# A recommendation tower on one core: layer 2 with samples on the partitions, layer 3 on VectorE, one store at the end, another order of small loads

## The chip, the core and the metric

The kernel runs on one core of one Trainium2 chip. Its engines are TensorE (PE in the profile, with PEld for its weight loads), VectorE (DVE), ScalarE (ACT), GpSimd (POOL) and SyncE (SP, whose queue issues most DMAs). They run side by side and wait for one another by semaphores. The metric is the device time of one execution in microseconds, the median of the timed runs.

## What is computed

```python
e = jnp.stack([tbl_0[ids[:, 0]], ..., tbl_25[ids[:, 25]]], axis=1)     # 1024 samples x 26 fields x 32
x1 = einsum('bik,bjk,hij->bhk', e, e, W1) + b1                         # 128 maps
x2 = einsum('bik,bjk,hij->bhk', x1, e, W2) + b2                        # 128 maps
z = sum(concatenate([x1, x2], axis=1), axis=-1)                        # 1024 x 256
h = maximum(concatenate([z, dense_ctx], axis=1) @ W_top1 + b_top1, 0)  # 272 -> 512
h = maximum(h @ W_top2 + b_top2, 0)                                    # 512 -> 256
y = h @ W_top3                                                         # 256 -> 1
```

All inputs and the output (1024 x 1) are fp32.

## The kernel before

The 1024 samples are eight tiles of 128. The program writes out each engine's instructions in order, with explicit semaphores; there is no scheduler. What stands earlier on an engine goes first, and a wait holds all that is behind it there.

*Set-up.* SP loads the ids, W1, W2, b1 and b2, the 16 rows of W_top1 that belong to the dense inputs (`w_dense`, L309), and six small tables (`parts`). PE runs warm-up matmuls (`warm_up`, L630, counts in `WARM_UP`), transposes the ids and spreads them (L649), repeats the dense weights onto 80 partitions (L656, which waits for `w_dense`), transposes the dense inputs in fp32 (L662) and W2 (L671), and multiplies W2 with a symmetrised W1 (`CIN`, L682). DVE symmetrises W1 (`w1_sym`), makes the one-hot rows of tile 0 (L529), splits the tables in bf16 parts (L511), folds the CIN result (`fold`, L372) and then makes tile 0. ACT drains each PE result from PSUM (L826). `zero_blocks` (L832) has ACT clear two of the four `block_e` buffers. PE turns the folded result into the weights of the third moments (`cubic_weights`, L734 to L746).

*Ring.* Four PSUM banks (`ring`) take PE's results in turn. Fill number n goes to bank n mod 4, and PE waits until ACT has drained fill n - 4. The numbers (`half_fill`, `layer1_fill`) count all fills of the program.

*Tiles.* POOL gathers the 20 fields with large tables by indirect DMA, 20 issues a tile, two tiles ahead (L364). The other six fields come from PE: `pick_rows` multiplies one-hot rows with the table parts, fifty matmuls; the last ten go into a corner of `h2_bank`. DVE adds the parts (`add_parts`, L536), transposes the fields (L543) and makes pair products (L552, L575), in two halves (`make_tile`). ACT copies the fields into block diagonals (`diagonals_au`, eight instructions, L861; `diagonals_t`, four, L868). PE's loop for tile k is: first half of the moments (L720), layer 1 of tile k-1 (L768 to L773), second half of the moments, layer 2 of tile k-1 (L783), the picks of tile k+1 (L705), the sums of tile k (L754 to L758) and layer 3 of tile k-1 (L792). ACT's loop is: diagonals of tile k, z of tile k-1 (L894), the copy of y of tile k-2 (L914), the moments' drains (L878 to L888) with layer 1 between them (L901), and layer 2 of tile k-1 with bias and relu (L907). PE's first half of moments waits for all twelve diagonals of the tile and for DVE's products.

Layer 2 keeps its 256 outputs on the partitions, in two groups of 128, each from four matmuls; layer 3 is two matmuls with one output row; y is stored tile by tile (`store`, L326).

Of the kernel before, what the change touches and what calls it, by code (L numbers as in the profile page):

```python
# [13 lines left out]
def build_tower(nc, dense, ids, tables, w_top1, b_top1, w_top2, b_top2, w_top3, w1, b1, w2, b2, out, gram_rows):  # L14
# [5 lines left out]
    P = 128  # L20
# [72 lines left out]
    with ExitStack() as ctx:  # L93
# [43 lines left out]
        wt3 = sb("wt3", [P, C2])  # L137
# [3 lines left out]
        acts = sb("acts", [P, C1 + C2, P])  # L141
        h1_sb, h2_sb = acts[:, 0:C1, :], acts[:, C1:C1 + C2, :]
        cross = acts[:].rearrange("p c b -> p (c b)")[:, 0:GT * N_AU]
        assert GT * N_AU <= (C1 + C2) * P
# [15 lines left out]
        y_sb = sb("y_sb", [1, 2, P])  # L160
# [3 lines left out]
        bias2 = sb("bias2", [P, C2])  # L164
# [8 lines left out]
        def picked_at(x):  # L173

            if x < NX - 1:
                return hot_p[:, x * PARTS * K:(x + 1) * PARTS * K]
            return h2_bank[:, (C2 + 1) * P:(C2 + 1) * P + PARTS * K]

# [6 lines left out]
        HIGH = 1  # L185

# [14 lines left out]


# [7 lines left out]
        y_out = [sem(f"y_out{slot}") for slot in range(2)]  # L210
# [8 lines left out]
        dense_parts, w_ready, w_left = sem("dense_parts"), sem("w_ready"), sem("w_left")  # L219

        w_repeated = sem("w_repeated")
        ring_full, z_full, h2_full, y_full = sem("ring_full"), sem("z_full"), sem("h2_full"), sem("y_full")
# [4 lines left out]
        z_ready, h2_ready, y_ready = sem("z_ready"), sem("h2_ready"), sem("y_ready")  # L227
# [12 lines left out]
        F_CIN_A, F_CIN_U, F_CW = F_CIN + GA // 2, F_CIN + GA, F_CIN + len(CIN)  # L240
        F_M0 = F_CW + -(-NV // 4)
        HALF = 6
        F_T1 = F_M0 + 2 * HALF
        PER_TILE = 2 * HALF + C1
# [5 lines left out]
        def layer1_fill(k):  # L250
            return F_T1 + k * PER_TILE + (HALF if k < TILES - 1 else 0)

# [20 lines left out]
        WARM_UP = (8, 2, 2, 10)  # L273
# [29 lines left out]
        def _(sp):  # L303
            sp.dma_start(ids_all[:], ids.rearrange("(t p) f -> p t f", p=P)).then_inc(ids_in, 16)
            sp.dma_start(w1_raw, w1.rearrange("h i j -> h (i j)")).then_inc(w1_in, 16)
# [3 lines left out]
            sp.dma_start(w_dense, w_top1[2 * P:2 * P + DC, :]).then_inc(w_dense_in, 16)  # L309
# [8 lines left out]
            with nc.allow_non_contiguous_dma(reason="small vectors onto the partitions"):  # L318
                sp.dma_start(wt3[:], w_top3.rearrange("(c p) a -> p (c a)", p=P)).then_inc(mlp_in, 16)
                sp.dma_start(bias1[:], b_top1.rearrange("(c p) -> p c", p=P)).then_inc(mlp_in, 16)  # L320
                sp.dma_start(bias2[:], b_top2.rearrange("(c p) -> p c", p=P)).then_inc(mlp_in, 16)
            rows = gram_rows.rearrange("i l b -> (i l) b")
            singles = rows[0:GT * T0, :].rearrange("(t s) b -> s t b", s=T0)
            def store(k):
                sp.wait_ge(y_ready, k + 1)
                sp.dma_start(out[batch(k), :].rearrange("b a -> a b"), y_sb[:, k % 2, :]).then_inc(y_out[k % 2], 16)  # L326
# [658 lines left out]
```

## Time and profile before

| | |
|---|---|
| median of 3 runs | 263.16 us (262.48 to 264.62) |
| the profiled execution, device time | 264.25 us |
| its span on the core | 262.4 us |
| PE, PE weight loads, DVE, ACT, POOL busy | 97%, 95%, 77%, 67%, 61% of the span |
| the chain that ended last, by engine | PE 89%, ACT 6%, DMA 3% |

A matmul in fp32 shows as two records, a transpose in fp32 or a matmul in bf16 as one. PE matmuls are pipelined, so the time of a group is read from its start to the next group's start, not from the mean of its records. "Idle before" is the time in which an engine had nothing running, with the engine that ended it behind an arrow.

### The profile page before, as it was taken

Reading aid. Unit: us, or ns where it says so; the run is one execution under the profiler, and the core shown is the slowest. Engines: PE = TensorE matmul, PEld = TensorE weight load, DVE = VectorE, ACT = ScalarE, POOL = GpSimd, SP = SyncE. Lnnn points to the kernel's source line nnn. Section 1 sums busy time; section 2 is a strip of 40 time slices with the busy share of each in tenths; the row PEclk is TensorE's granted clock in tenths of the full one; section 3 lists DMA queues with packets and bytes.
Section 4 is the critical chain, followed back from the end, with each engine's and each line's share of the span. In section 5 each row is a group of like instructions: output and inputs, shape, how many; then the busy total and the mean of one; then the engine's idle time right before and its main releaser. Section 6 shows DMA issues by size and latency. Waiting matters only on the chain.

```text
span 262.4 us, 6389 instructions
## 1 busy us (share of the span) xinstructions
PE 255.4 (97%) x2622; PEld 248.0 (95%) x2622; DVE 201.6 (77%) x406; ACT 175.6 (67%) x403; POOL 159.3 (61%) x168
## 2 busy tenths in 40 slices
PE   7798999999999999999999999999999999999996
PEld 7488999999999999999999999999999999999995
DVE  6588799998999999949993999399939993950000
ACT  4387527989676866776677667766777677766513
POOL 4778887777777777777777777777777710000000
PEclk9679999999999999999999999999999999999999
DMA  7660000002600240014002500240024001000000
GB/s 229 184 164 16 8 13 15 17 11 48 149 13 15 50 63 13 15 38 77 15 13 38 74 16 16 38 73 13 16 41 73 15 5 23 4 3 0 16 12 0
DMA packets 18171, 10.77 MB, mean 41 GB/s; under 512 B 6678, under 2 KB 17616, under 8 KB 18016
## 3 DMA queue, kind: packets, MB, share of 16 engines
q1 hardware_dynamic: 11984, 7.69, 11.0%
q0 software_dynamic: 5120, 2.63, 8.3%
q8 instruction: 20, 0.33, 0.5%
q10 hardware_dynamic: 1040, 0.07, 0.3%
q14 instruction: 7, 0.06, 0.1%
HBM read 9.69 MB, written 0.68 MB: 40 GB/s over the span
## 4 chain that ended last, share of the span: by engine, by line
PE 89%; ACT 6%; DMA 3%; SPq 1%; issue 1%
PE ring L720 35%; PE z_bank L754 21%; PE h_bank L783 6%; PE hot_p L705 5%; PE ring L682 3%; PE ring L771 3%; DMA acts<-in_W_top_dram 3%; PE ring L773 3%; ACT block_e L861 2%; PE h_bank L792 2%; PE ring L746 2%; PE ring L768 1%; PE ring L662 1%; PE h_bank L705 1%; ACT early L826 1%; PE ring L734 1%
## 5 line engine op out<-in xcount | busy, mean ns | idle before, releaser
L364 POOL DMA_INDIRECT rows_e<-in_tbl_dram,ids_all x160 | 158.5, 991 | 50.9 <-issue 48.1
L720 PEld LDWEIGHTS ring<-block_e,pairs 128*80 128x80 f32 (+1 forms) x1024 | 95.8, 172 | 1.7 <-issue 1.3
L720 PE MATMUL ring<-block_e,pairs 128*80 128x44 f32 (+1 forms) x1024 | 96.8, 260 | 0.2 <-ACT early L878 0.2
L552 DVE TENSOR_TENSOR pairs<-emb_p,emb_t 128x512 f32<-128x512 f32 (+1 forms) x48 | 63.1, 1343 | 0.3
L754 PE MATMUL z_bank<-early,cubic_w 128*128 128x128 f32 x496 | 57.1, 276 | 0.0
L754 PEld LDWEIGHTS z_bank<-early,cubic_w 128*128 128x128 f32 x496 | 56.0, 192 | 0.0
L878 ACT ACTIVATE early<-ring 128x432 f32<-128x432 f32 x64 | 33.7, 530 | 16.3 <-PE ring L720 15.3
L861 ACT ACTIVATE block_e<-emb_t 32x256 f32<-32x256 f32 x64 | 41.9, 654 | 1.4
L529 DVE TENSOR_SCALAR cin<-cin,row_f 125x768 bf16<-125x768 f32 (+1 forms) x60 | 32.1, 618 | 0.2
L884 ACT ACTIVATE early<-ring 64x160 f32<-64x160 f32 x64 | 19.0, 296 | 17.9 <-PE ring L720 17.5
L552 DVE TENSOR_TENSOR pairs<-hot_p,emb_t 128x800 f32<-128x800 f32 (+1 forms) x32 | 28.0, 920 | 0.3
L536 DVE TENSOR_REDUCE rows_e<-hot_p 128x64 f32<-128x192 f32 (+1 forms) x16 | 5.8, 403 | 19.9 <-PE h_bank L705 19.9
L868 ACT ACTIVATE block_e<-emb_t 32x160 f32<-32x160 f32 x32 | 15.4, 481 | 1.5 <-DVE emb_t L543 0.8
L783 PE MATMUL h_bank<-acts,wt 128*128 128x128 f32 x128 | 16.2, 280 | 0.0
L543 DVE STREAM_TRANSPOSE emb_t<-rows_e 128x256 f32<-128x256 f32 (+3 forms) x48 | 15.4, 345 | 1.0
L894 ACT ACTIVATE z_sb<-z_bank,bias_z 128x128 f32<-128x128 f32 x8 | 2.9, 367 | 18.4 <-PE z_bank L758 18.4
L783 PEld LDWEIGHTS h_bank<-acts,wt 128*128 128x128 f32 x128 | 15.0, 192 | 0.0
L771 PE MATMUL ring<-z_sb,wt 128*128 128x128 f32 x64 | 14.0, 301 | 0.0
L888 ACT ACTIVATE early<-ring 16x320 f32<-16x320 f32 x32 | 13.7, 428 | 0.4
L705 PE MATMUL hot_p<-parts,cin 125*128 125x96 bf16 x280 | 13.3, 204 | 0.0
L705 PEld LDWEIGHTS hot_p<-parts,cin 125*128 125x128 bf16 x280 | 12.9, 97 | 0.1
L901 ACT ACTIVATE acts<-ring,bias 128x128 f32<-128x128 f32 x32 | 10.6, 366 | 3.1 <-PE ring L773 2.9
(110 smaller groups left out, 283.0 us busy)
## 6 DMA issues: line engine op xcount, KB each, us to landing
rows_e<-in_tbl_dram,ids_all POOLq DMA_INDIRECT x160, 2.3
cin<-gram_rows SPq DMA_DIRECT2D x6, 375.0 KB
cubic_w<-in_L_rec_W_dram SPq DMA_DIRECT2D x1, 1664.0 KB, 7.4
wt<-in_W_top_dram SPq DMA_DIRECT2D x2, 512.0 KB, 3.8
parts<-in_tbl_dram SPq DMA_DIRECT2D x6, 125.0 KB
gram_rows<-early SPq DMA_DIRECT2D x8, 80.0 KB
gram<-gram_rows SPq DMA_DIRECT2D x8, 56.0 KB
early<-in_L_rec_W_dram SPq DMA_DIRECT2D x1, 338.0 KB, 3.6
```

The source lines that it names most:

```text
L364: nc.gpsimd.indirect_dma_start(out=rows_e[:, k % 2, f * K:(f + 1) * K], out_offset=None, in_=tables[f], in_offset=bass.IndirectOffsetOnAxi ...
L529: nc.vector.tensor_scalar(dst[:, at:at + n * P], src[:, (j * NX + x) * P:(j * NX + x + n) * P], row_f[:, c:c + 1], None, ALU.is_equal).the ...
L543: nc.vector.transpose(dst, rows_e[:, k % 2, f * K:(f + n) * K]).then_inc(emb_ready, 1)
L552: nc.vector.tensor_tensor(dst, in0, in1, ALU.mult).then_inc(pairs_ready, 1)
L705: mm = nc.tensor.matmul(picked_at(x), hot[:, at:at + P], view(upper, chunk_at(x, c) * K * 2 + BIG, [N_CHUNKS * K * 2, PARTS], [2, K]), sta ...
L720: mm = nc.tensor.matmul(bank[0:rows, to:to + Q * cols], pairs[:, u, b, r0:r0 + rows], view(block_flat[u], b * Q * QS + f0, [QS, Q], [1, co ...
L754: mm = nc.tensor.matmul(z2_bank[:, 0:P], cubic_w[:, c, :], rhs, start=(c == 0), stop=(c == NV - 1))
L771: nc.tensor.matmul(bank[:, 0:P], wt1[:, 1, cols], z_sb[:, 1, :], start=False, stop=False)
L783: mm = nc.tensor.matmul(h2_bank[:, m * P:(m + 1) * P], wt2[:, c, m * P:(m + 1) * P], h1_sb[:, c, :], start=(c == 0), stop=(c == C1 - 1))
L861: nc.scalar.activation(view(block_flat[k % 2 * 2 + h][lanes], q * QS + 1, [Q * QS, UB], [GA, 2], [1, GA]), view(emb[lanes], h * UB, [1, UB ...
L878: nc.scalar.activation(view(m1, at, to, [P, L1], blocks), view(bank[:], 0, [L1, Q], [1, L1], [Q * L1, nb]), ACT.Copy).then_inc(drained, 1)
L884: nc.scalar.activation(view(m2[odd * N_AU:(odd + 1) * N_AU], at, to, [P, NC2], blocks), view(bank[low], odd, [L2, Q], [2, NC2], [Q * L2, n ...
```

## The change

Layer 2 puts samples on the partitions: h1 is the stationary operand, W_top2 moves, four matmuls of 256 columns. Bias, relu and layer 3 become two DVE instructions (`output`): an add, and a max with 0 times W_top3 with a sum along the row, into column k of `y_sb`. At the end PE transposes `y_sb`, ACT copies it, and one DMA stores all 1024 values. `wt3` and `bias2` are therefore loaded onto all partitions. The corner of `h2_bank` for the last ten picks is gone: they become a fill of the ring, which ACT drains into `last_picks`. `w_dense` is loaded second instead of sixth; b1 and b2 are waited for later on DVE; the dense inputs are written and transposed as bf16; `zero_blocks(3)` moves behind ACT's CIN drains; `WARM_UP` goes from (8, 2, 2, 10) to (8, 4, 2, 12).

```diff
-        F_T1 = F_M0 + 2 * HALF
-        PER_TILE = 2 * HALF + C1
+        F_T1 = F_M0 + 2 * HALF + 1
+        PER_TILE = 2 * HALF + C1 + 1
...
+        def pick_fill(k):
+            return F_PICK if k == 0 else F_T1 + (k - 1) * PER_TILE - 1
...
-        WARM_UP = (8, 2, 2, 10)
+        WARM_UP = (8, 4, 2, 12)
...
             sp.dma_start(ids_all[:], ids.rearrange("(t p) f -> p t f", p=P)).then_inc(ids_in, 16)
+            sp.dma_start(w_dense, w_top1[2 * P:2 * P + DC, :]).then_inc(w_dense_in, 16)
...
-            sp.dma_start(w_dense, w_top1[2 * P:2 * P + DC, :]).then_inc(w_dense_in, 16)
...
+            for dst, row in ((wt3, w_top3.rearrange("n a -> (n a)")), (bias2, b_top2)):
+                sp.dma_start(dst[:], bass.AP(row.tensor, row.offset, [[0, P], [1, N2]])).then_inc(mlp_in, 16)
...
-                if k:
-                    store(k - 1)
-            store(TILES - 1)
+            sp.wait_ge(y_copied, 1)
+            sp.dma_start(out.rearrange("(t b) a -> t (b a)", b=P), y_rows).then_inc(y_out, 16)
...
-            dve.wait_ge(b_in, 32)
...
+            dve.wait_ge(b_in, 32)
+            copy(view(w1_sym, R_ONE, [1, 1]), bias_in[:, 0:1], w1_ready)
             nc.vector.tensor_scalar(bias_z[:], bias_in[:, 1:2], float(K), None, ALU.mult).then_inc(bias_ready, 1)
...
+                    if x == NX - 1:
+                        dve.wait_ge(drained, pick_fill(k) + 1)
+                        src = last_picks
...
+            def output(k):
+
+                h2 = h2_bank[:, 0:N2]
+                dve.wait_ge(h2_full, k + 1)
+                if k == 0:
+                    dve.wait_ge(mlp_in, 16 * 4)
+                nc.vector.tensor_tensor(h2, h2, bias2[:], ALU.add).then_inc(h2_biased, 1)
+                dve.wait_ge(h2_biased, k + 1)
+                nc.vector.scalar_tensor_tensor(h2, h2, 0.0, wt3[:], ALU.max, ALU.mult,
+                                               accum_out=y_sb[:, k:k + 1]).then_inc(y_ready, 1)
...
                 products_au(k, 0)
+                if k >= 2:
+                    output(k - 2)
                 add_parts(k)
...
-                    mm = nc.tensor.transpose(bank[0:DR, i * P:(i + 1) * P],
-                                             view(cin, (T0 + k) * RW + R1 + c * DR, [1, DR]), ident[:])
+                    mm = nc.tensor.matmul(bank[0:DR, i * P:(i + 1) * P],
+                                          view(cin_halves, ((T0 + k) * RW + R1) * 2 + c * DR, [1, DR]),
+                                          upper_half(ident[:], (1, P)), start=True, stop=True)
...
-                mm.then_inc(hot_full, 1)
+                    if x == NX - 2:
+                        mm.then_inc(hot_full, 1)
+                mm.then_inc(ring_full, 1)
...
+                if k:
+                    pe.wait_ge(y_ready, k)
+                for c in range(C1):
+                    pe.wait_ge(drained, layer1_fill(k) + c + 1)
+                    mm = nc.tensor.matmul(h2_bank[:, 0:N2], h1_sb[:, c, :], wt2[:, c, :],
+                                          start=(c == 0), stop=(c == C1 - 1))
...
-                layer3(k - 1)
             layer1(TILES - 1)
             layer2(TILES - 1)
-            layer3(TILES - 1)
+            pe.wait_ge(y_ready, TILES)
+            nc.tensor.transpose(z_bank[0:TILES, 0:P], y_sb[:], ident[:]).then_inc(y_full, 1)
...
-            zero_blocks(3)
...
+            zero_blocks(3)
...
+            def last_pick(k):
+                drain(pick_fill(k), last_picks, P, PARTS * K)
...
                 moments(k, 1)
-                layer2(k - 1)
+                if k + 1 < TILES:
+                    last_pick(k + 1)
```

On ACT, in the loop from the end of one tile's moments to the next tile's diagonals, before (`acts<-h_bank` is layer 2, `block_e<-emb_t` the diagonals, `y_sb` the copy of y):

```order
L888 ACTIVATE early<-ring 16x4x10x8
L907 ACTIVATE acts<-h_bank,bias 128x128 [waits h2_full]
L907 ACTIVATE acts<-h_bank,bias 128x128
L861 ACTIVATE block_e<-emb_t 32x16x16 [waits emb_ready]
L861 ACTIVATE block_e<-emb_t 32x16x16 x3
L868 ACTIVATE block_e<-emb_t 32x16x10 [waits emb_ready]
L894 ACTIVATE z_sb<-z_bank,bias_z 128x128 [waits z_full]
L895 ACTIVATE z_sb<-z_bank 128x128
L914 ACTIVATE y_sb<-h_bank 1x128 [waits y_full]
```

and the same stretch now:

```order
L899 ACTIVATE early<-ring 16x4x10x8
L837 ACTIVATE acts<-ring 128x96 [waits ring_full]
L872 ACTIVATE block_e<-emb_t 32x16x16 [waits emb_ready]
L872 ACTIVATE block_e<-emb_t 32x16x16 x3
L879 ACTIVATE block_e<-emb_t 32x16x10 [waits emb_ready]
L905 ACTIVATE z_sb<-z_bank,bias_z 128x128 [waits z_full]
L906 ACTIVATE z_sb<-z_bank 128x128
```

Ahead of the diagonals now stands the drain of the last picks, which waits for the end of the picks; it stood behind layer 2 only before.

On PE, from layer 2 of one tile to the first half of moments of the next, before:

```order
L783 MATMUL h_bank<-acts,wt 128x128 [waits drained,wt2_in]
L783 MATMUL h_bank<-acts,wt 128x128 [waits drained] x3
L783 MATMUL h_bank<-acts,wt 128x128 x4
L705 MATMUL hot_p<-parts,cin 128x96 [waits pairs_ready,picked,hot_ready]
L705 MATMUL h_bank<-parts,cin 128x96 [waits h2_ready]
L754 MATMUL z_bank<-early,cubic_w 128x128 [waits drained]
L792 MATMUL h_bank<-acts,wt 1x128 [waits picked,h2_ready]
L720 MATMUL ring<-block_e,pairs 128x108 [waits drained,pairs_ready,diag_ready]
```

and now:

```order
L803 MATMUL h_bank<-wt,acts 128x256 [waits drained,wt2_in]
L803 MATMUL h_bank<-wt,acts 128x256 [waits drained] x3
L722 MATMUL hot_p<-parts,cin 128x96 [waits pairs_ready,picked,hot_ready]
L722 MATMUL ring<-parts,cin 128x96 [waits drained]
L773 MATMUL z_bank<-early,cubic_w 128x128 [waits drained]
L739 MATMUL ring<-block_e,pairs 128x108 [waits drained,pairs_ready,diag_ready]
```

Layer 2 has half as many matmuls of twice the columns, the last picks wait for the ring instead of layer 2's relu, and nothing stands between the sums and the next moments.

On DVE, in a tile from the third on, after the first half of the products:

```order
L375 COPY pairs<-emb_p 128x16x16
L553 TENSOR_TENSOR h_bank<-h_bank,bias 128x256 [waits h2_full]
L555 SCALAR_TENSOR_TENSOR h_bank,y_sb<-h_bank,wt 128x256 [waits h2_biased]
L541 TENSOR_REDUCE rows_e<-hot_p 128x64 [waits hot_full]
L541 TENSOR_REDUCE rows_e<-hot_p 128x3x32
L541 TENSOR_REDUCE rows_e<-acts 128x32 [waits drained]
L559 STREAM_TRANSPOSE emb_t<-rows_e 128x320 [waits picked,gathered_t0]
```

The two h_bank rows are new; the last reduction now reads what ACT drained.

## Rows read from the trace of the kernel before

**Rows 1.** The page, part 1: busy us (share), instructions.
```profile
PE 255.4 (97%) x2622; PEld 248.0 (95%) x2622; DVE 201.6 (77%) x406; ACT 175.6 (67%) x403; POOL 159.3 (61%) x168
```

**Rows 2.** The chain that ended last, set-up: start us, us, what.
```profile
3.27 7.25 DMA acts<-in_W_top_dram
...
12.55 3.56 PE ring L662 x16
...
16.72 1.59 ACT block_e L832
18.31 3.18 ACT early L826 x7
...
21.53 9.04 PE ring L682 x52
```

**Rows 3.** Timeline, the repeat matmul: start, us, what, [idle before, releaser].
```profile
10.56 1.99 PE L656 MATMUL h_bank<-acts 16*80 16x512 f32 x2 [1.64 <-DMA acts<-in_W_top_dram]
```

**Rows 4.** Windows on PE: stretch, length, busy (instructions), granted clock, DMA share, GB/s.
```profile
9.20:9.40 0.20, 0.00 (x0) 0.50 0.27 26
...
15.90:16.00 0.10, 0.10 (x3) 0.80 1.13 186
```

**Rows 5.** The chain that ended last, tiles 1 to 3.
```profile
69.30 2.23 PE ring L630 x20
71.53 5.84 PE ring L720 x64
...
97.87 6.03 PE ring L720 x64
...
112.20 1.86 PE h_bank L783 x16
...
116.23 6.99 PE z_bank L754 x62
...
123.89 0.53 PE h_bank L792 x4
```

**Rows 6.** Timeline, ACT's first drain behind the CIN drains.
```profile
34.63 0.60 ACT L826 ACTIVATE cubic_w<-ring 128x512 f32<-128x512 f32 x1 [3.53 <-PE ring L746]
```

**Rows 7.** Timeline of DVE's start; waits of DVE: total us, times, longest.
```profile
10.43 0.17 DVE L375 COPY pairs<-early 128x16 f32<-128x16 f32 x1 [2.65 <-DMA bias_in<-in_L_rec_b_dram]
...
13.22 5.27 DVE L529 TENSOR_SCALAR pairs<-pairs,row_f 125x768 bf16<-125x768 f32 x10
...
DVE rows_e L536 <- PE h_bank L705: 19.9, 6, 4.0
DVE cin L375 <- ACT cin L826: 2.8, 2, 1.9
```

**Rows 8.** Timeline of DVE, tiles 1 and 2.
```profile
68.64 1.75 DVE L552 TENSOR_TENSOR pairs<-hot_p,emb_t 128x800 f32<-128x800 f32 x2
...
83.19 0.76 DVE L543 STREAM_TRANSPOSE emb_t<-rows_e 128x256 f32<-128x256 f32 x2
...
91.85 1.75 DVE L552 TENSOR_TENSOR pairs<-hot_p,emb_t 128x800 f32<-128x800 f32 x2
```

**Rows 9.** The gathers: timeline of the 56th, and landing over all 160.
```profile
79.06 0.94 POOL L364 DMA_INDIRECT rows_e<-in_tbl_dram,ids_all  x1 [0.31 <-issue]
...
DMA to landing us min/median/max: 2.2/2.3/4.5
```

**Rows 10.** Timeline of ACT's diagonals, tile 3.
```profile
114.61 5.41 ACT L861 ACTIVATE block_e<-emb_t 32x256 f32<-32x256 f32 x8
120.04 1.99 ACT L868 ACTIVATE block_e<-emb_t 32x160 f32<-32x160 f32 x4
```

**Rows 11.** Groups by line, DVE: count, busy us, mean ns, idle before.
```profile
L402 DVE SCALAR_TENSOR_TENSOR wt<-wt,later 80x512 f32<-80x512 bf16 x1 | 0.7, 729 | 0.0
```

**Rows 12.** The chain that ended last, the end.
```profile
257.44 1.85 PE h_bank L783 x16
...
260.62 0.27 ACT y_sb L914
```

More of the change, by code:

```diff
@@ L209, in build_tower @@
         gram_out, gram_in = sem("gram_out"), sem("gram_in")
-        y_out = [sem(f"y_out{slot}") for slot in range(2)]
+        y_out = sem("y_out")
         ident0, ident_ready, row_ready = sem("ident0"), sem("ident_ready"), sem("row_ready")
@@ L341, in _ @@
                     spread_ids(sp, k + 2, ids_rest[:, k * NX * P:(k + 1) * NX * P])
-                if k:
-                    store(k - 1)
-            store(TILES - 1)
-            for slot in range(2):
-                sp.wait_ge(y_out[slot], TILES // 2 * 16)
+            sp.wait_ge(y_copied, 1)
+            sp.dma_start(out.rearrange("(t b) a -> t (b a)", b=P), y_rows).then_inc(y_out, 16)
+            sp.wait_ge(y_out, 16)
         @block.gpsimd
@@ L380, in dense_rows_parts @@
                 left = [dense_rest[:, i * P:i * P + TILES * DC] for i in range(2)]
-                at = T0 * RW + R1
+                at, step = (T0 * RW + R1) * 2, RW * 2
                 dve.wait_ge(dense_in, 16)
-                nc.vector.memset(view(cin, at + 9 * DC, [RW, TILES], [1, DC]), 0.0).then_inc(dense_parts, 1)
+                nc.vector.memset(view(cin_halves, at + 9 * DC, [step, TILES], [1, DC]), 0.0).then_inc(dense_parts, 1)
                 nc.vector.tensor_tensor(left[0], words, upper_half(words, (1, TILES * DC)),
                                         ALU.subtract).then_inc(dense_parts, 1)
-                copy(view(cin, at, [RW, TILES], [3 * DC, 3], [1, DC]),
+                copy(view(cin_halves, at, [step, TILES], [3 * DC, 3], [1, DC]),
                      upper_half(words, (DC, TILES), (0, 3), (1, DC)), dense_parts)
@@ L390, in dense_rows_parts @@
                                         ALU.subtract).then_inc(dense_parts, 1)
[L391 removed]
+                copy(view(cin_halves, at + DC, [step, TILES], [3 * DC, 3], [1, DC]),
                      upper_half(left[0], (DC, TILES), (0, 3), (1, DC)), dense_parts)
                 dve.wait_ge(dense_parts, 4)
[L394 removed]
+                copy(view(cin_halves, at + 2 * DC, [step, TILES], [3 * DC, 3], [1, DC]),
                      view(left[1], 0, [DC, TILES], [0, 3], [1, DC]), dense_parts)
@@ L623, in _ @@
                     one_hot(k + 1)
+            output(TILES - 2)
+            output(TILES - 1)
         @block.tensor
```

87 lines of the change are left out of this document (27 added, 60 removed).

## The prediction

> **What bounds the kernel now.** I read the page's busy times first, then the chain of work that ended last in order of time, then the waits and the timeline around the places the change touches. TensorE (PE) is busy 255.4 of 262.4 us [rows 1], and from 21.5 us on the chain is PE almost without a break. So a gain exists only where PE does less, or where PE waits.
>
> There are two regimes. *Set-up, up to 21.5 us:* PE waits for the small load of the dense weights, issued sixth at 3.27 us and landing 7.25 us later; then come the repeat matmul, 1.99 us, sixteen fp32 transposes, 3.56 us, and a train on ScalarE (ACT): the last dense drain, a 1.59 us zeroing of block_e, and seven W2 drains, 3.18 us. Only then do the CIN matmuls start, at 21.53 us [rows 2]. PE's granted clock is part of this: PE runs out of work at 8.92 us, 1.64 before 10.56 [rows 3]; by 9.2 us its clock is at half (1.2 GHz), and it is full again (2.4 GHz) from 15.9 us [rows 4]. So the repeat matmul and the transposes run at half speed.
>
> *Tiles, 71.5 us on:* a tile runs from one first half of moments to the next, 97.87 to 124.42 us, 26.55 us without a wait of PE: moments and layer 1, layer 2 at 1.86, the picks 2.17, the sums 7.66, layer 3 at 0.53 us [rows 5].
>
> **Set-up, part by part.** The dense-weight load goes from sixth to second. It then lands with the first loads, well before PE wants it: PE ends the id matmuls at 8.92 us, or 9.3 with the two added warm-up matmuls (10 of them take 2.23 us at full clock [rows 5], so 0.45 us). The 1.6 us of waiting is gone. If the clock stays full, the repeat matmul takes half of 1.99, 1.0 us, and ends at 10.3. The bf16 transposes cost at most the fp32 ones at full clock, 1.8 us, and probably half of it; either way they hide under the drains: ACT now has one copy (0.6 us) and eleven drains in a row, at the 0.45 us each of the seven W2 drains, say 0.47. That ends at 10.3 + 0.6 + 5.2 = 16.1 us, since the 1.59 us zeroing is moved behind the CIN drains, where ACT waits 3.53 us for PE [rows 6]; without that cover it would cost its 1.6 us again. CIN starts at 16.0 instead of 21.5: **-5.5 us**. If the clock falls as it does today, the repeat matmul keeps its 2.0 us, the sixteen transposes take 1.8 at half clock and the 26 W2 transposes about 0.22 us each until the clock is back at 15.9: CIN starts at about 18.4, -3.1 us. These are the two ends.
>
> Can VectorE (DVE) follow? Today it waits 2.65 us for b1 and b2 at 10.43; now only five late instructions wait for them, so about 1.6 of that is won (the whole symmetrising takes 2.8 us, 10.43 to 13.22). Its waits for CIN drains, 2.8 us in two, vanish as CIN comes early [rows 7]. DVE is therefore 4.4 us earlier when it makes tile 0. Tile 1's first T products end at 68.64 + 1.75 = 70.39 us [rows 8], so at 66.0. PE reaches moments(1,0) at 71.53 - 5.5 + 0.45 (two more warm-ups) = 66.4. No wait, but 0.4 us of slack where there was 1.1. **-5.1 us** at this point.
>
> Then GpSimd (POOL). Its gathers run back to back and nothing in the change moves them. The 56th of 160, the last that DVE's first transposes of tile 2 need, issues at 79.06 and lands 2.3 us later, at 81.4 [rows 9]. Today DVE comes at 83.19, after the one-hot of tile 2; now it would come at 78.8 and wait until 81.4. From there to the end of its first T products it takes 10.4 us today (83.19 to 91.85 + 1.75 [rows 8], a wait of 0.34 among it) and 11.0 with the new output step: 92.4. PE, 66.4 + 25.8, comes at 92.2. I charge **+0.3 us**, ends 0 and 1.5 (a landing as late as the slowest, 4.5, would be 2 more). In tile 3 the gathers land 25.0 us later (20 times 0.94 and 0.31 us), 106.4, and DVE is through at 117.4; PE comes at 92.4 + 25.9 = 118.3. From there PE's margin grows by 0.9 us a tile.
>
> The Trainium skill, "SBUF — State Buffer", "Who interferes with whom", says that a vector instruction with two SBUF inputs contends with GpSimd reading SBUF, and that one with at most one SBUF input does not. The new DVE steps have one input in PSUM and would leave the gathers alone by it; the folds, with two SBUF inputs, come earlier but are no more. No run here shows yet whether the gathers lengthen with them; it would show in the POOL rows of the fold stretch.
>
> **A tile, part by part.** Layer 3's two matmuls go: -0.53. The first half of moments behind them takes 6.03 us against 5.84 behind the warm-ups [rows 5], so the 0.19 us refill goes too. Layer 2 becomes four matmuls of 256 columns for eight of 128, the same column total. CIN's 32 records of 224 and 20 of 160 columns make 10,368 columns in 9.04 us [rows 2], 0.87 ns each; 8 x 256 x 0.87 = 1.79 us for 1.86: -0.07 (ends 0 and -0.15). The fifty pick matmuls stay.
>
> What is added lands on ACT. Today ACT starts its eight diagonals 0.5 us behind layer 2, at 114.61, and ends the T diagonals at 120.04 + 1.99 = 122.03 [rows 10]; PE needs them at 124.42, 2.4 us of slack. The new drain of the last picks stands ahead of the diagonals and waits for the end of the picks, 116.23 in today's time. Then: 0.04 to start, 0.25 for the drain, 7.42 for the diagonals and 0.05 to PE, 7.76 us after the picks; PE has 7.66 us of sums there. Queued behind the drain are all twelve diagonals, and PE waits for them: 0.1 to 0.3 us. I take **+0.2** (ends 0 and 0.6). Tile: 26.55 - 0.53 - 0.19 - 0.07 + 0.2 = 25.96, -0.59.
>
> DVE's two output instructions (about 1 us) stand where DVE waits for the picks anyway, 19.9 us in six tiles, up to 4.0 [rows 7], and layer 2 ends 2.17 us before the picks do: nothing. In tile 2, where that cover is gone, they are in the 11 us above. The seven stores taken from SP's queue freed nothing that PE waits for; the two broadcast loads of 256 columns land long before tile 2.
>
> **The end.** Layer 1 of the last tile lost layer 3 as its cover while ACT makes z: only about 0.27 of the 0.72 is won there. Today 1.33 us of ACT and PE follow layer 2 (259.29 to 260.62), then a copy of 0.27 and 1.5 us of store [rows 12]. Now: DVE add and DVE max-multiply-sum on 128x256. The second kind takes 0.729 us for 512 columns [rows 11]; for 256 I take 0.42 and 0.50 with 0.1 of hand-over (ends: half of 0.729 each, and all of it), then 0.5 for a transpose and its hand-over: 1.52 for 1.33, the copy and the store as before, **+0.2** (-0.2 to +0.7).
>
> **Sum**, on the profiled execution: 71.53 to 66.4, -5.1; tile 1 has no refill to win, -0.4; the gathers +0.3; five tiles (2 to 6) of -0.59, -2.9; last tile -0.4; tail +0.2. Total -8.3 us: its span 262.4 becomes 254.1 and its 264.25 us 255.95. It ran 1.1 us above the median of the three timed runs, 263.16; from that median the forecast is **254.9 us**.
>
> **Rivals.**
> 1. *The clock still falls in the set-up.* The rows do not tell whether the idle gap let it fall or what ran just ahead: it was down 0.3 us after PE went idle, and the id matmuls ahead of it stay [rows 3, 4]. Against it: no idle gap is left. Then -3.1 instead of -5.5, and the gathers' 0.3 is not paid: 257.0 us; if it falls only for a later part, about 255.8. The Trainium skill, "TensorE: Matmul & The Clock Gate", Part 1, has it that throttled is the default and activity releases it; by that, a PE without a gap keeps its clock, and the time is the forecast's.
> 2. *The gathers give the start back.* If they come 1.5 us later than I place them, or DVE does, tile 2 waits that long: 256.4 us.
> 3. *More than forecast:* no wait for ACT, the tail shorter: 252.8 us.
> 4. *The set-up gains little* (b1, b2, the tables or ACT hold CIN near 20.5 us), and the tiles alone gain: 258.9 to 262 us.
> 5. *Slower.* The last-pick drain makes PE idle before each first half of moments. If that idle reached the 1.64 us after which today's clock is found at half, and the clock then took 5 us of half speed to recover, six tiles would cost 6 x (1.6 + 2.5) = 25 us against 8 won: 280 us. The point is a wait of about 1.6 us; I get 0.1 to 0.3, so it needs diagonals 1.4 us slower than the rows.
>
> **Chances.** Forecast 0.45 (its own range 253.9 to 255.5); clock falls, wholly or in part, 0.31; gathers 0.08; more than forecast 0.07; little set-up gain 0.06; slower 0.03. The range 252.6 to 258.2 leaves out the last two and some of the tails. A median of three runs tells about 1% (2.6 us, the runs spread over 2.1) from no change: faster by that is below 260.5, which holds for all but half of rival 4 and rival 5: 0.93, 0.04 and 0.03.
>
> **What would show it.** CIN's first matmul near 16 us with a granted clock of 1.00 from 9 to 16 us (right), near 18.4 with 0.50 there (rival 1); moments(1,0) near 66.4 and moments(2,0) near 92.4, with the wait there on DVE or ACT; tile distance 25.9 to 26.0 us; a wait of PE for ACT's diagonals of 0.1 to 0.3 us in each tile; DVE waiting for gathers at tile 2 for 2 to 3 us; 3.3 us from the last layer 2 to the end. Waits of DVE for gathers beyond tile 3, or PE waits over 0.6 us in a tile, would make the prediction wrong.

## The result, and the profile of the changed kernel

| | median us | of its executions | ratio to before |
|---|---|---|---|
| before | 263.85 | 262.48 to 264.62 | |
| changed | 259.58 | 258.45 to 261.92 | 0.984 (0.980 to 0.988) |
| changed, executed again later | 259.58 | 256.88 to 260.38 | 0.986 (0.983 to 0.989) |

The change wins about 4.3 us, not the 8.3 that were forecast, and the time lies above the range. The profiled execution is the one of 261.92 us, with a span of 260.1. Its busy times, against [rows 1]:

```profile
PE 251.7 (97%) x2535; PEld 244.9 (94%) x2535; DVE 210.1 (81%) x430; ACT 171.0 (66%) x388; POOL 158.5 (61%) x168
```

In this execution the set-up came out as forecast. Timeline of PE (start, us, what), where [rows 2, 3] had 10.56, 12.55 and 21.53:

```profile
8.98 1.08 PE L676 MATMUL h_bank<-acts 16*80 16x512 f32 x2
9.99 1.12 PE L682 MATMUL ring<-ident,cin 128*80 128x128 bf16 x16
...
15.86 1.40 PE L703 MATMUL ring<-pairs,early 128*128 128x224 f32 x6 [0.62 <-ACT early L837]
```

PE ran at full clock there, and CIN starts 5.7 us earlier. All of that is gone by tile 2 (moments(k,0) is the first half of the moments of tile k): moments(2,0) starts at 97.99 us, before at 97.87 [rows 5]. The chain that ended last (start, us, what) shows where:

```profile
59.04 6.56 DMA rows_e<-in_tbl_dram,ids_all
65.62 0.51 DVE emb_t L559
...
66.75 1.72 DVE pairs L568 x2
...
68.72 9.30 PE ring L739 x64
...
97.99 6.10 PE ring L739 x64
```

The 40th gather, the last of tile 1, is issued at 59.04 and lands 6.56 us later, where the median of all gathers is 2.4. DVE waits 2.01 us for it, PE 2.38, and moments(1,0) starts at 68.72 instead of the 66.4 forecast. Then the half takes 9.30 us for 5.84. Windows on PE (stretch, length, busy and instructions, granted clock, DMA share, GB/s):

```profile
69.70:70.70 1.00, 1.00 (x8) 0.60 0.08 6
70.70:71.70 1.00, 1.00 (x9) 0.50 0.11 10
...
75.70:76.70 1.00, 1.00 (x6) 0.50 0.14 11
76.70:77.70 1.00, 1.00 (x16) 0.99 0.12 16
```

Behind the 2.38 us of idle PE runs at half clock for about 6.5 us. What is new beside the late gather stands in the timeline of SP's queue, of the changed kernel:

```profile
58.21 0.42 SPq L340 DMA_DIRECT2D wt<-in_W_top_dram  x1
58.67 0.41 SPq L304 DMA_DIRECT2D cin<-gram_rows  x1
```

These are W_top2 (512 KB) and the ids of tile 2, spread over 125 partitions (375 KB). In the kernel before they went out at 63.83 and 64.31 us, when the gathers of tile 1 (the last issued at 58.95) had landed:

```profile
63.83 0.43 SPq L338 DMA_DIRECT2D wt<-in_W_top_dram  x1
64.31 0.41 SPq L298 DMA_DIRECT2D cin<-gram_rows  x1
```

They are released by the moments of tile 0, so the earlier start moved them by 5.6 us, into gathers that nothing had moved.

From tile 2 on things are close to the forecast: a tile takes 26.07 us (97.99 to 228.35 for five) for 25.96. The chain at the end of a tile:

```profile
220.20 0.45 PE ring L722 x10
220.67 0.25 ACT acts L837
220.92 0.53 ACT block_e L872
...
228.30 0.04 issue
228.35 6.10 PE ring L739 x64
```

Here ACT's drain of the last picks and the diagonals behind it are on the path, and the first half takes 6.10 us. The tail, in the same view:

```profile
255.14 1.74 PE h_bank L803 x8
256.91 0.45 DVE h_bank L553
...
258.23 0.27 ACT emb_t L958
```

### The profile page after: what moved, and what is told of

It reads as the page before. It is cut to its first block, busy times and chain, and to the rows that moved or that the text cites. A ratio compares the mean times of both kernels' runs of the same rounds, so it can differ in the third digit from the quotient of the medians.

```text
span 260.1 us, 6204 instructions
## 1 busy us (share of the span) xinstructions
PE 251.7 (97%) x2535; PEld 244.9 (94%) x2535; DVE 210.1 (81%) x430; ACT 171.0 (66%) x388; POOL 158.5 (61%) x168
## 4 chain that ended last, share of the span: by engine, by line
PE 57%; POOL 17%; ACT 14%; issue 6%; DMA 4%; DVE 1%; DVEq 0%
PE ring L739 33%; POOL rows_e L364 17%; ACT block_e L872 10%; PE h_bank L803 6%; PE z_bank L773 5%; PE hot_p L722 4%; ACT block_e L879 4%; PE ring L790 3%; PE ring L792 3%; DMA rows_e<-in_tbl_dram,ids_all 3%; PE ring L787 1%; DMA ids_all<-in_ids_dram 1%; PE ring L722 1%; DVE pairs L568 1%; ACT acts L837 0%
## 5 line engine op out<-in xcount | busy, mean ns | idle before, releaser
L739 PEld LDWEIGHTS ring<-block_e,pairs 128*80 128x80 f32 (+1 forms) x1024 | 99.0, 176 | 4.3 <-issue 2.5
L739 PE MATMUL ring<-block_e,pairs 128*80 128x44 f32 (+1 forms) x1024 | 100.1, 265 | 2.9 <-DVE pairs L568 2.4
L895 ACT ACTIVATE early<-ring 64x160 f32<-64x160 f32 x64 | 19.0, 297 | 18.8 <-PE ring L739 18.4
L553 DVE TENSOR_TENSOR h_bank<-h_bank,bias 128x256 f32<-128x256 f32 x8 | 3.5, 433 | 32.1 <-PE h_bank L803 32.1
L803 PE MATMUL h_bank<-wt,acts 128*128 128x256 f32 x64 | 15.7, 388 | 0.0
L837 ACT ACTIVATE acts<-ring 128x96 f32<-128x96 f32 x8 | 2.0, 251 | 17.3 <-PE ring L722 17.2
L803 PEld LDWEIGHTS h_bank<-wt,acts 128*128 128x128 f32 x64 | 11.6, 190 | 1.2
```

The lines of the kernel that those rows point to most:

```text
L739: mm = nc.tensor.matmul(bank[0:rows, to:to + Q * cols], pairs[:, u, b, r0:r0 + rows], view(block_flat[u], b * Q * QS + f0, [QS, Q], [1, co ...
L803: mm = nc.tensor.matmul(h2_bank[:, 0:N2], h1_sb[:, c, :], wt2[:, c, :], start=(c == 0), stop=(c == C1 - 1))
L895: nc.scalar.activation(view(m2[odd * N_AU:(odd + 1) * N_AU], at, to, [P, NC2], blocks), view(bank[low], odd, [L2, Q], [2, NC2], [Q * L2, n ...
```

## The experiments

Stations of the profiles, in us. The tile is a fifth of the way from moments(2,0) to moments(7,0). "Idle" is PE's, just before moments(1,0); where it is 0 the first record overlaps the matmul ahead by up to 0.17 us. A mean clock, where one is given, is PE's granted clock averaged over an execution; 1.00 is full speed throughout. The profile of both_later is of its slowest execution, 261.21 us; the other three took 256.72 to 258.35.

| kernel | median | ratio (95%) | CIN | moments(1,0) | idle | moments(2,0) | tile |
|---|---|---|---|---|---|---|---|
| changed | 259.58 | 0.984 (0.980 to 0.988) | 15.86 | 68.72 | 2.38 | 97.99 | 26.07 |
| changed_again | 259.58 | 0.986 (0.983 to 0.989) | 16.26 | 68.35 | 1.62 | 94.33 | 26.05 |
| both_later | 257.84 | 0.976 (0.971 to 0.981) | 15.54 | 71.35 | 0 | 97.25 | 26.08 |
| wt2_later | 261.41 | 0.987 (0.980 to 0.994) | 15.92 | 68.59 | 2.22 | 97.82 | |
| ids_later | 257.09 | 0.977 (0.970 to 0.984) | 16.25 | 67.26 | 0.51 | 93.32 | 26.06 |
| warm_22 | 259.64 | 0.985 (0.980 to 0.991) | 16.05 | 69.17 | 0.37 | 95.19 | |
| w_dense_sixth | 258.81 | 0.982 (0.977 to 0.987) | 20.11 | 70.43 | 0 | 96.35 | 26.08 |
| pick_inside | 257.53 | 0.977 (0.972 to 0.981) | 18.11 | 68.42 | 0 | 94.18 | 25.76 |
| ids_later_pick | 256.60 | 0.974 (0.970 to 0.979) | 16.02 | 67.10 | 0.59 | 92.93 | 25.76 |
| fill_128_rows | 255.53 | 0.969 (0.966 to 0.972) | 16.74 | 67.41 | 0.21 | 93.24 | 25.76 |
| fill_48_rows | 255.46 | 0.968 (0.966 to 0.971) | 16.58 | 66.86 | 0 | 92.63 | 25.76 |

**Do the loads hold the gather, and which?** SP waits for tile 1's T gathers ahead of W_top2, of the ids, or of both (one listing for the three kernels):

```diff
                 if k == 0:
                     sp.wait_ge(w_parts, 2)
                     sp.dma_start(wt2[:], ...)                    # both_later: the wait ahead of this
+                    sp.wait_ge(gathered[1][1], 16 * len(GATHERED_T))            # ids_later: here
                 if k + 2 < TILES:
                     spread_ids(sp, k + 2, ...)                   # wt2_later: wait and wt2 behind this
```

> Theory A (the 512 KB load of W_top2 and the 375 KB load of tile 2's ids, issued at 58.2 and 58.7 us, hold up the last gather of tile 1, and the clock falls behind the wait): with both loads held back until tile 1's T gathers have landed, the 40th gather lands in 2.3 to 2.6 us instead of 6.56, DVE's wait of 2.01 us is gone, moments(1,0) starts at 66.4 to 66.8 us and takes 5.8 us instead of 9.30, moments(2,0) starts at 92.2 to 92.8; the whole 5.0 to 5.6 us shorter than the changed kernel: 254.0 to 254.8 us. Theory B (the gather is late by itself: its table, POOL's descriptors, DVE's folds): the gather lands as late as before, moments(1,0) at 68.7, 259 to 260 us.

> Only the 512 KB load of W_top2 is held back; the 375 KB of ids go out 0.4 us earlier than in the changed kernel. If the bytes count, the ids alone delay the gather by somewhat under half of the 4.2 us: landing 3.5 to 4.5 us, a wait of PE below 0.5 us, no fall of the clock, 254.3 to 255.5 us. If the order in the queues counts and the W_top2 load is the one in front, landing below 3 us and 254.0 to 254.8. If it is the ids' small packets, landing 5 to 6.5 us and 257 to 260 us. Theory B: 259 to 260 us.

> Only the 375 KB load of the ids is held back; the 512 KB of W_top2 go out where they did. If the bytes count: landing 4 to 5 us, a wait of PE of 0 to 0.7 us, 254.5 to 256 us. If W_top2 is the one that holds the gather: landing 5 to 6.5 us, 257 to 260 us. If the ids' packets are the cause: landing below 3 us, 254.0 to 254.8 us. Theory B: 259 to 260 us.

With the ids held back the time falls to 257.09 us, with W_top2 alone held back it does not (261.41). Chain of wt2_later, the same picture as in the changed kernel:

```profile
59.66 5.82 DMA rows_e<-in_tbl_dram,ids_all
65.50 0.51 DVE emb_t L559
...
68.59 9.30 PE ring L739 x64
```

In ids_later the gathers issued at 58.00 and 59.25 (the 40th) land in 3.4 and 3.7 us beside W_top2 alone, DVE doesn't wait for them, and the first half takes 6.07 us. In all five profiles in which the ids went out ahead of the 40th gather (changed, changed_again, wt2_later, warm_22, changed_fill) it lands in 5.8 to 6.7 us. So the load of 375 KB is what holds this gather and not the larger one of 512 KB: that the bytes count is refuted, and so is theory B for this gather. Holding back W_top2 as well adds nothing that these runs can tell (both_later 0.976, ids_later 0.977).

Not all of the time comes back. 254.0 to 254.8 us was expected of both kernels; they had 257.84 and 257.09. The profile of both_later shows a second loss: its 40th gather lands in 2.4 us, yet moments(1,0) starts at 71.35, because PE had waited 2.47 us for DVE in tile 0 already and run at half clock behind that. The question on POOL's gathers below takes this up.

**Is the second half of the loss the clock?** Ten more warm-up matmuls keep PE busy up to the late gather: `WARM_UP = (8, 4, 2, 22)`.

> Both loads stay; ten more warm-up matmuls (2.3 us) fill PE's idle time before moments(1,0). Theory A with the clock as its second half: moments(1,0) still starts at 68.5 to 69.0 us, but takes 5.8 us instead of 9.30, moments(2,0) at 94.4 to 94.9, 255.9 to 256.6 us. If the half clock does not come from the idle time but from the loads or the gathers: still 9.3 us and 259 to 260 us.

In the profile yes: moments(1,0) at 69.17, 6.07 us long, moments(2,0) at 95.19, 2.8 earlier than in the changed kernel. The median did not move, and the forecast of 256 us failed. Part of the reason shows in changed_again: PE's idle time was 1.62 us there, and no fall followed it.

```profile
68.35 6.07 PE L739 MATMUL ring<-block_e,pairs 128*128 128x108 f32 x64 [1.62 <-DVE pairs L568]
```

So the fall costs 3.5 us in the first profile, and nothing in the second, whose gather was late too. Of the changed kernel's eleven executions three have the mean clock of the profile with the fall, 0.987; the other two of these took 259.39 and 259.49 us, no longer than four of the six at 0.999 or 1.00, which took 259.58 to 259.84. No profile shows one of these four, and what holds them is open.

**How much of the set-up gain arrives?** The load of the dense weights goes back to sixth place.

```diff
-            sp.dma_start(w_dense, ...).then_inc(w_dense_in, 16)       # second
...
+            sp.dma_start(w_dense, ...).then_inc(w_dense_in, 16)       # sixth
```

> The load of the dense weights goes back to sixth place, all else as in the changed kernel. CIN then starts near 18.4 us instead of 15.9, with PE at half clock for a while. If the 5 us won in the set-up are lost again to the ids' load and the gathers: tile 0's and tile 1's gathers are then in time, or late by less, moments(2,0) at 95 to 97 us instead of 97.99, and the whole is no slower than the changed kernel: 256.5 to 259.5 us. If the set-up gain reaches the end: 2.4 us slower, 262 us.

CIN starts 4.2 us later than in the changed kernel (20.11, where 18.4 was expected), PE has no wait before moments(1,0), moments(2,0) starts at 96.35, and the time is 258.81 us, no longer than with the early start. Without the ids' load held back, the early start is worth nothing that these runs can tell.

**What do the last picks cost?** ACT's drain of them moves in between the two groups of diagonals.

```diff
                 diagonals_au(k, 0)
+                if k > 1:
+                    last_pick(k)
                 diagonals_au(k, 1)
...
-                if k + 1 < TILES:
-                    last_pick(k + 1)
```

> ACT's drain of the last picks moves in among the diagonals, behind the first four of twelve, so the other diagonals no longer queue behind the end of the picks. If that queue is what costs 0.24 us of wait and 0.26 us of longer first half (6.10 for 5.84) in each tile: no wait of PE for ACT from tile 3 on, first halves at 5.84 to 5.9, tile distance 25.55 to 25.65 for 26.05, six tiles 2.4 to 3.0 us: 256.6 to 257.4 us against the changed kernel's 259.6. If the sums' last matmuls or DVE set the first half anyway: tile distance 26.0, within 0.5 us of the changed kernel.

> Both edits: tile 2's ids held back until tile 1's gathers have landed, and the drain of the last picks among the diagonals. If the two losses are separate they add: 257.1 for the first alone, less 2.4 to 3.0: 254.1 to 254.8 us. If DVE is the next bound in tiles 2 and 3 (its first T products ended 0.9 us before PE needed them in tile 2): the first half of tile 2 gains nothing and the sum is 254.8 to 255.5.

A tile falls from 26.06 to 25.76 us. In the timeline of ACT, ids_later_pick, the drain meets its data without a wait, and the diagonals end 1.7 us before PE needs them (116.95 against 118.69):

```profile
108.53 2.81 ACT L873 ACTIVATE block_e<-emb_t 32x256 f32<-32x256 f32 x4
111.37 0.25 ACT L838 ACTIVATE acts<-ring 128x96 f32<-128x96 f32 x1
111.64 2.70 ACT L873 ACTIVATE block_e<-emb_t 32x256 f32<-32x256 f32 x4
114.93 2.02 ACT L880 ACTIVATE block_e<-emb_t 32x160 f32<-32x160 f32 x4 [0.59 <-DVE emb_t L560]
```

Six tiles at 0.3 are 1.8 us; the 2.4 to 3.0 expected had added the wait (0.24) and the longer first half (6.10 for 5.84) as two losses, and they overlap: the 5.84 is counted from the end of the matmul ahead, which the first record overlaps by 0.17 where PE does not wait. Pick_inside has 257.53 without any edit of the loads, 2.0 below the changed kernel and just above its forecast. Ids_later_pick, at 256.60, stays above both of its forecasts (254.1 to 255.5); only its two executions at a mean clock of 1.00, 255.07 and 255.27, come that low. The profile of pick_inside shows something else too: CIN at 18.11.

**The clock in the set-up.** Pick_inside, timeline of PE, and windows on it (columns as above):

```profile
5.31 1.91 PE L650 MATMUL z_bank<-ident 128*128 128x128 f32 x8
7.16 2.97 PE L669 MATMUL ring<-ids_t,ident 48*125 48x128 f32 x24
10.06 1.31 PE L676 MATMUL h_bank<-acts 16*80 16x512 f32 x2
11.30 1.93 PE L682 MATMUL ring<-ident,cin 128*80 128x128 bf16 x16
```

```profile
11.00:12.00 1.00, 1.00 (x8) 0.50 0.40 129
...
13.00:14.00 1.00, 1.00 (x8) 0.50 0.48 148
14.00:15.00 1.00, 1.00 (x10) 0.90 0.76 187
```

PE is busy without a gap from 1.52 to 16 us, and its clock still falls, as in rival 1. The eight warm-up records ahead of the id matmuls took 1.91 us here and 1.06 in the changed kernel's profile, so the clock also came up about 1 us later, if one goes by the durations (the clock column reads 1.00 there in both). Below, this is the late rise. Between the rise and the fall, PE did only matmuls of 48 and of 16 rows (24 and 2 records). Two kernels on top of ids_later_pick add two matmuls behind the second group of id matmuls, of 128 rows or of 48:

```diff
                 mm.then_inc(ring_full, 1)
+                if n == F_SPREAD + 1:
+                    warm_up(2)                         # fill_48_rows: two id matmuls into z1_bank
```

> On top of the held-back ids and the moved drain: two more warm-up matmuls of 128 rows between the second and the third group of the id matmuls, which have 48 rows. Theory F (in executions whose clock rises late, about 7 us, the stretch of 48-row and 16-row matmuls lets it fall at about 10.8 us although PE has no idle time): with 128-row work in the midst the clock never falls in the set-up; the profile shows the transposes behind the repeat matmul in 1.1 us, CIN at 15.9 to 16.8 (0.5 later than without for the same rise), no timed run at a mean clock of 0.993; runs at 1.00: 255.3 to 256.0 us, the median at or below that of the kernel without it, 256.6. Theory G (the fall has nothing to do with rows): the runs at 0.987 to 0.993 stay about as many as the four of six before, and the median is 0.3 to 0.5 us worse.

> The same place and the same time, but the two added matmuls have 48 rows like the id matmuls around them. Theory F: the stretch of 48-row and 16-row matmuls is 0.5 us longer, so the clock falls in the set-up in nearly all executions: transposes behind the repeat matmul at 1.9 us, CIN at 18 to 18.7, five or six of six runs below 1.00, median 257.0 to 258 us. Theory G: as the kernel with 128-row matmuls, within 0.5 us.

Both came out near 255.5 us, every execution at a mean clock of 0.998 or more. Theory F had forecast 257.0 to 258 us and a fall in nearly all executions for 48 rows, so this forecast failed; but the clock had come up early in both profiles, so these runs could not tell rows apart. Run again, with their base and with the changed kernel:

> The held-back ids and the moved drain once more, beside the next kernel on the same chip. Theory H (two more matmuls, 0.5 us, ahead of the repeat matmul hold the clock): some runs at a mean clock of 0.987 to 0.993 again, 256.4 to 257.8 us, median 256 to 257. Theory I (chips differ): as the next kernel, 255.0 to 255.6 us, all at 1.00.

> With the two added 48-row matmuls. Theory H: all runs at 1.00, 254.9 to 255.6 us. Theory I: the same mix as the kernel without them on this chip.

> The changed kernel, unaltered, six more executions. If two mechanisms share the miss: runs at a mean clock of 1.00 near 259.5 us (load against gathers, a wait in tile 1, no fall), at 0.993 near 258.4 (the clock falls in the set-up, CIN at 18.1, the gathers are then in time), at 0.987 from 259.5 to 262 (a fall of 6.8 us in tile 1 behind the wait); none below 258. If the collision were a matter of the one profiled execution: some runs at 255 to 256.

> The changed kernel with only the two added matmuls. With the clock held in the set-up by Theory H every execution runs into the load of the ids: CIN at 16.5, DVE waits 1.5 to 2.2 us for the 40th gather, runs at 1.00 or 0.987, median 259.3 to 260.5 us, no better than the changed kernel. If the clock in the set-up is what costs: 257 us or less.

pick_again 256.97 us (0.976, 0.973 to 0.979), fill_again 257.31 (0.975, 0.970 to 0.980), changed_fill (the changed kernel with the two 48-row matmuls) 260.33 (0.985, 0.980 to 0.989). The added 48-row matmuls by themselves do not hold the clock (fill_again had 258.5 us at a mean clock of 0.987 twice in six): theory H fell. With the load of the ids in place they win nothing: in changed_fill's profile PE waits 2.40 us before moments(1,0), and the half takes 9.30. Changed_again had one execution at 256.88 us, which its expectation had excluded.

**Does DVE hold POOL's gathers in tile 0?** pick_again's profile has CIN at 15.89 and yet moments(1,0) at 68.66. POOL, and DVE's first transposes of tile 0 (timelines):

```profile
25.82 5.26 POOL L365 DMA_INDIRECT rows_e<-in_tbl_dram,ids_all  x1 [0.30 <-issue]
```

```profile
28.21 2.03 DVE L373 TENSOR_TENSOR cin<-cin 128x144 f32<-128x144 f32 x9
32.44 0.77 DVE L560 STREAM_TRANSPOSE emb_t<-rows_e 128x256 f32<-128x256 f32 x2 [2.19 <-DMA rows_e<-in_tbl_dram,ids_all]
```

The 16th gather takes 5.26 us instead of 0.94 and ends at 31.08, 0.8 after DVE's last fold; DVE waits 2.19 us for it. In both_later it was the 15th, and there the loss went on to PE (timelines of POOL, DVE and PE):

```profile
24.15 6.79 POOL L365 DMA_INDIRECT rows_e<-in_tbl_dram,ids_all  x1 [0.30 <-issue]
33.56 0.77 DVE L560 STREAM_TRANSPOSE emb_t<-rows_e 128x256 f32<-128x256 f32 x2 [3.46 <-DMA rows_e<-in_tbl_dram,ids_all]
43.80 6.42 PE L740 MATMUL ring<-block_e,pairs 128*128 128x108 f32 x41 [2.47 <-DVE pairs L569]
```

In the kernel before the 16th gather was issued at 23.81 us and DVE came for it at 34.55. Two kernels leave out the second operand of the folds (so their sums are not the model's), on top of ids_later and of fill_48_rows:

```diff
-                            add(dst, of_i, of_j, folded)
+                            nc.vector.tensor_scalar(dst, of_i, 1.0, None, ALU.mult).then_inc(folded, 1)
```

> On top of the held-back ids, the folds of the CIN result read one operand instead of two (the second is left out, so the sums are not those of the reference); the two splits of the tables ahead of them keep their two operands. Theory D (POOL's gathers stretch beside DVE instructions with two operands in SBUF): the gather at 19.7 us still takes 2.3 us, those from 22.3 us on take 0.94 to 1.3 instead of 1.2 to 6.8; tile 0's 16th gather lands by 28 us in every profile, DVE does not wait for it (0.60 us with the held-back ids, 3.46 with both loads held back), moments(1,0) at 66.4 to 66.9. Theory E (any DVE instruction on SBUF stretches them, or the gathers stretch by themselves): 1.2 to 6.8 us as before, the same waits.

> The kernel with held-back ids, moved drain and two added matmuls, with folds that read one operand instead of two (the second is left out, so the sums are not the reference's; the folds are about 1.6 us shorter as well). Theory D (two-operand folds hold POOL's gathers): gathers 15 and 16 of tile 0 take 0.94 to 1.05 us, DVE does not wait for them, and every run lies at 254.5 to 255.3 us, spread below 1 us. Theory E: DVE comes earlier and waits the longer for gathers of up to 6.8 us; 255 to 258.6 us as before.

> The same kernel with its two-operand folds, as a control on the same chip: some runs at 254.9 to 255.6 us, some at 256.6 to 258.6, as in its eleven runs so far.

In fold_one_input the gather beside the two-operand splits of the tables is as long as ever, and those beside the one-operand folds (23.15 to 29.2 us) are short:

```profile
19.73 2.33 POOL L365 DMA_INDIRECT rows_e<-in_tbl_dram,ids_all  x1 [0.30 <-issue]
...
24.22 0.95 POOL L365 DMA_INDIRECT rows_e<-in_tbl_dram,ids_all  x1 [0.30 <-issue]
...
26.72 1.04 POOL L365 DMA_INDIRECT rows_e<-in_tbl_dram,ids_all  x1 [0.30 <-issue]
```

Pick_inside, whose two-operand folds follow the same start of CIN (18.11 for 18.07), has 2.69 us for the last of these gathers, at 26.53. So the second operand carries most of the stretching, but not all of it: in fold_one_fill's profile two gathers beside one-operand folds still took longer than 0.94:

```profile
27.95 1.48 POOL L365 DMA_INDIRECT rows_e<-in_tbl_dram,ids_all  x1 [0.30 <-issue]
29.74 1.76 POOL L365 DMA_INDIRECT rows_e<-in_tbl_dram,ids_all  x1 [0.30 <-issue]
```

What this does to the time is not settled. CIN started at 18.07 and 20.16 in the two profiles, and at such a start the 16th gather is short beside two-operand folds too (0.94 us in pick_inside, 0.95 in fill_third), so they cannot show whether DVE's wait for it goes. fold_one_input had 256.58 us (0.972, 0.968 to 0.977). fold_one_fill (median 256.83, ratio 0.970, 0.964 to 0.976) had runs at 254.56, 254.74 and 255.42 us with the clock full, and three near 258.4 with a mean clock of 0.986 to 0.987; its control fill_third 256.83 and 257.69 with the clock full, four near 258.5 without, median 258.47 (0.979, 0.975 to 0.983). At full clock that is about 2 us, but of three runs against two, the one-operand folds are 1.6 us shorter by themselves, and the kernel of fill_third, run as fill_48_rows and fill_again, took 254.90 to 257.98 us at full clock. So what the two-operand folds cost is not shown. The runs near 258.5 go with the clock: in the profiles of fold_one_fill and fill_third, of 258.46 and 258.55 us, CIN starts at 20.16 and 20.18.

**Rows once more**, with 128-row matmuls at one place, and behind each of the three groups:

> Two 128-row matmuls between the second and third group of the 48-row id matmuls. If rows are the cause: in executions whose clock rises late (eight warm-ups in 1.9 us) the repeat matmul still takes 1.08 us and the transposes 1.1; runs at 1.00 or with a short fall only (0.993), none at 258.5 us; median 255 to 257. If not: late executions fall at about 10.6 us as with 48-row matmuls and end at 258.4 to 258.6 us.

> Two 128-row matmuls behind each of the three groups of id matmuls, two fewer ahead of them. If rows are the cause: no fall in the set-up in any execution, median 255 to 256.5 us. If not: the same mix as with the other kernel.

fill_128_again 255.96 us (0.970, 0.967 to 0.973), fill_spread 257.14 (0.974, 0.971 to 0.976; its CIN starts at 18.79, with six added matmuls ahead of it). In all twelve executions the mean clock was 0.998 or more; on the same chip, a few minutes before, that held for five of the twelve of fold_one_fill and fill_third, with 48-row matmuls. fill_spread's profile has the late rise (its first eight id matmuls took 1.64 us, the next 1.14), and no fall behind it:

```profile
6.30 1.64 PE L670 MATMUL ring<-ids_t,ident 48*125 48x128 f32 x8
...
8.51 1.14 PE L670 MATMUL ring<-ids_t,ident 48*125 48x128 f32 x8
...
11.92 1.08 PE L678 MATMUL h_bank<-acts 16*80 16x512 f32 x2
```

Five profiles with the late rise and no 128-row matmul between the id matmuls fell in the set-up (pick_inside, w_dense_sixth, fold_one_input, fold_one_fill, fill_third; w_dense_sixth behind 0.46 us of idle time, the others without any); none of the thirteen with an earlier rise did. One late profile with 128-row matmuls held. That fits the rows as the cause, but it rests on one profile and on the mean clocks; 48-row and 128-row fillings were not run side by side in late executions, and why the rise is late in some executions is open.

The best of the kernels that were run twice is fill_128_rows: 255.53 and 255.96 us in two measurements, 0.969 and 0.970 of before, 3.6 to 4 us below the changed kernel. It holds the ids back, drains the last picks among the diagonals, and adds two warm-ups.

## Why the prediction was wrong, step by step

*Right.* CIN at 16.0, and at full clock (15.86 in the profile), DVE early enough for tile 0 (30.09 for the transposes, 4.5 us earlier than before), zeroing hidden; layer 2 at 1.80 us for 1.79; the tail, 3.2 us behind the last layer 2 for 3.3; a wait of about 0.2 us for ACT's diagonals in each tile, as charged. One of its signs of being wrong came and meant nothing: in changed_again DVE waits for gathers in each tile up to 6, 0.6 to 1.9 us each, and from tile 2 on PE does not wait for DVE.

*Wrong: "nothing in the change moves them", of the gathers.* True of their issue, and the step stopped there. It checked the last AU gather of tile 2 with a landing of 2.3 us, and took tile 1's T gathers for granted: "No wait, but 0.4 us of slack". But what the start releases moved as well, two loads of SP's queue among it, and they now lie beside the last gathers of tile 1. This is rival 2's mechanism at another place, and its price was 2.3 us in the profile and 3.5 more by the clock that fell behind it, not 1.5; the sum had this wait at nothing. In the profile: 68.72 for 66.4 (2.3), the half 9.30 for 5.84 (3.5), tile 2's own charge not needed (-0.2), five tiles at 0.11 (0.55), the rest -0.15: 6.0 us, and 260.1 less 254.1 is 6.0. Of the medians the miss is 4.7 us (259.58 for 254.9): holding the ids back returned about 2.5 (257.09), the tiles are another 0.6, and the remaining 1.6 or so are not assigned; the gathers held in tile 0 and the clock of the set-up are the losses known to be left.

*Wrong: rival 1 argued away by "no idle gap is left".* The gap was not needed: the clock fell in four profiles without one. Then CIN starts at 18.1 to 20.2, and about the price named (-3.1 instead of -5.5, with the gathers then in time) is what pick_inside's profile shows. For the changed kernel the two losses may exclude each other: an early start meets the ids' load, a late one has lost the time already. That would explain why ten of its eleven executions lie at 258.2 to 261.9 either way, but it is argued and not shown, since no profile of the changed kernel has the fall in the set-up. Rival 5's point, a wait of about 1.6 us, did not hold either: 1.62 us left the clock full.

*Mis-sized: the folds.* "The folds, with two SBUF inputs, come earlier but are no more" is so, but earlier they lie on the gathers that DVE needs next. Before there were 10.7 us between the issue of the 16th gather and DVE's need, now 4.4; DVE waits 0 to 3.5 us for it in the profiles. The prediction says that no run showed yet whether gathers lengthen beside the folds; the kernel before showed it, with gathers of 3.11 and 2.58 us at 29.47 and 32.88.

*Mis-sized: the tile.* The refill of 0.19 us does not go as long as PE waits: in the chains first halves take 6.10 us behind a wait, 5.84 in pick_inside without one. So a tile won 0.48 and not 0.59 us; with the drain moved it wins 0.79, which is the sum of the three terms without the queue (0.53, 0.19, 0.07).

## What to carry to other kernels

When a stage is moved earlier, list every DMA that its end releases, and lay the new times over the transfers that do not move; for a stream that keeps its place, such as the gathers, what counts is its slack to the consumer that comes earlier. For a neighbour transfer ask how long it is under way, not only how large it is: here the smaller load held the gathers longer. A single profile shows one of several outcomes: look at the mean clock of all executions before believing that a stage runs at full clock, even if its engine has no gap.

## What the runs showed of the hardware

*A smaller load that holds gathers longer.* Windows of ids_later (W_top2 under way) and of wt2_later (ids under way), with gathers beside each; the last two columns are DMA share and GB/s:

```profile
60.60:62.00 1.40, 1.40 (x15) 1.00 0.98 345
```

```profile
60.00:61.00 1.00, 1.00 0.60 77
61.00:62.00 1.00, 1.00 0.55 74
```

With the gathers beside them, W_top2 shows at 345 GB/s, the ids for over 4 us at under 100 GB/s. The Trainium skill, "DMA: Bandwidth & Descriptors", "Why a DMA increments its semaphore by 16 and not by 1", says that a transfer is split over the largest number of engines up to 16 that divides the slowest dimension of both its sides; by that rule an estimate is 5 engines for 125 partitions and 16 for the 128 of W_top2. The rows don't contradict it (0.98 of the DMA share for W_top2; 5 of 16 is 0.31, gathers alone show 0.10 to 0.19 in the windows around, and the two windows of the ids show 0.55 and 0.60), but no profile lists single engines, and a load of the ids over 128 partitions was not tried.

*DVE's two-operand instructions hold POOL.* Gathers of 0.94 us took 1.2 to 6.8 beside them (5.26 in pick_again, 6.79 in both_later), and these two ended 0.8 us behind DVE's last fold. The Trainium skill, "SBUF — State Buffer", "Who interferes with whom", has it that a vector instruction with two SBUF inputs contends with GpSimd's reads, and infers that generating descriptors needs only writes and so is not stalled. The first agrees with the rows, 0.95 to 1.04 us beside most one-operand folds; but 1.48 and 1.76 us beside others say that it is not all. The second is not settled: a gather's issue is what got longer, but these gathers also read their ids from SBUF.

*A clock that falls under work.* In pick_inside it was at half from about 10.9 to 14 us with PE busy 1.00 of each microsecond. Behind idle times of 2.22, 2.38 and 2.40 us in tile 1 and of 2.47 us in tile 0 (wt2_later, changed, changed_fill, both_later) it fell too, behind 1.62 in changed_again it did not. The Trainium skill, "TensorE: Matmul & The Clock Gate", Part 1, has throttled as the default and activity as what releases it; the prediction took from it that a PE without a gap keeps its clock, and the rows of pick_inside speak against that reading.
